# Nine early two-layer tiles as seven block products, with their sums held in SBUF

### What does this kernel compute?

```python
def _ggc(x, adj, W, wih, whh, bih, bhh):
    m = adj @ (x @ W)
    gi = m @ wih.T + bih
    gh = x @ whh.T + bhh
    i_r, i_z, i_n = jnp.split(gi, 3, axis=-1)
    h_r, h_z, h_n = jnp.split(gh, 3, axis=-1)
    r = jax.nn.sigmoid(i_r + h_r)
    z = jax.nn.sigmoid(i_z + h_z)
    n = jnp.tanh(i_n + r * h_n)
    return (1.0 - z) * n + z * x
h = jnp.maximum(_layernorm(x, axis=-1), 0.0)
h = jax.nn.relu(_ggc(h, adj, W1, wih1, whh1, bih1, bhh1))
x = x + jax.nn.relu(_ggc(h, adj, W2, wih2, whh2, bih2, bhh2))   # x: (8192, 64)
```

### What does the change do?

Twelve tiles are visited early instead of fourteen: (10,0), (11,0) and (12,0) still as sixteen products, nine tiles of rows 13 to 15 and columns 0 to 2 as seven block products in PSUM banks `low`. VectorE copies or adds each result to sums in SBUF (`acc2` and `kept_more`), and in the row's own turn it adds the PSUM result to them before the join. Tiles (11,1) and (12,1) are visited in turns 11 and 12 with the rest of their rows. GpSimd's change of column j no longer waits for the sevens of that column. The layer-0 transposes are issued two blocks at a visit, at eight visits of turn 0. `ln_stat` shares storage with `rz_first`.

```diff
-    ROOM = {"one": 2, "two": 2, "fore": 3, "both": 3}
+    ROOM = {"one": 2, "two": 2, "fore": 3, "both": 3, "seven": 2}
-    H0_BEHIND = 3
+    H0_AT = [5, 7, 9, 10, 11, 12, 13, 14]
...
-    FORE_AT[1] = [(6,(15,0)),(7,(14,0)),(8,(13,0)),(9,(12,0)),(10,(11,0)),(11,(10,0))]
-    FORE_AT[2] = [(6,(15,1)),(7,(14,1)),(9,(13,1)),(11,(12,1)),(13,(11,1))]
-    FORE_AT[3] = [(6, (15, 2)), (7, (14, 2)), (10, (13, 2))]
-    EARLY = [tile for places in FORE_AT for place, tile in places]
-    FORE_ROWS = sorted({tile[0] for tile in EARLY})
+    FORE_AT[1] = [(6, (12, 0)), (7, (11, 0)), (8, (10, 0))]
+
+    KEPT_ROWS = [13, 14, 15]
+    SEVEN_AT = [[] for t in range(NB + 1)]
+    SEVEN_AT[1] = [(10, (15, 0)), (13, (14, 0)), (16, (13, 0))]
+    SEVEN_AT[2] = [(7, (15, 1)), (9, (14, 1)), (12, (13, 1))]
+    SEVEN_AT[3] = [(7, (15, 2)), (9, (14, 2)), (11, (13, 2))]
+    FORES = [tile for places in FORE_AT for place, tile in places]
+    SEVENS = [tile for places in SEVEN_AT for place, tile in places]
+    EARLY = FORES + SEVENS
+    FORE_ROWS = sorted({tile[0] for tile in FORES})
...
+        ln_stat = rz_first[:, 0, 0:3 * NB * C].rearrange("p (r n) -> p r n", r=3)
+
+        kept_more = sb("kept_more", [P, len(KEPT_ROWS), BLK])
...
+        def row_sums(t):
+            return (acc2[:, t], kept_more[:, KEPT_ROWS.index(t)]) if t in KEPT_ROWS else low
...
                 pool.wait_ge(tile_done, max(n for tile, n in number.items() if tile[0] == 1 and tile[2] == j
-                                            and (tile[1] <= j or tile[1:3] in EARLY)))
+                                            and (tile[1] <= j or tile[1:3] in FORES)))
...
+            def seven_product(turn, i, j):
+
+                if turn >= 2:
+                    pe.wait_ge(low_kept, turn - 1)
+                if SEVENS.index((i, j)) >= 1:
+                    pe.wait_ge(seven_kept, SEVENS.index((i, j)))
+                seven_products(i, j, True)
+
             def both_product(t, j):
                 opens = (t, j - 1) in EARLY or j == 0
+                if opens and t >= 2:
+                    pe.wait_ge(low_kept, t - 1)
+                if opens and t < NB and SEVEN_AT[t]:
+                    pe.wait_ge(seven_kept, 1 + SEVENS.index(SEVEN_AT[t][-1][1]))
+                seven_products(t, j, opens)
+
+            def seven_products(t, j, opens):
                 m = double_at[t, j]
-                if t >= 2 and opens:
-                    pe.wait_ge(low_kept, t - 1)
...
+            def turn_h0s(n):
+                if n in H0_AT:
+                    turn_h0(2 * H0_AT.index(n))
+                    turn_h0(2 * H0_AT.index(n) + 1)
...
-                act.activation(joint[:, :], low[0][:, S_PART], ACT.Copy).then_inc(right_moved, 1)
+                if t in KEPT_ROWS:
+                    act.wait_ge(kept_added, KEPT_ROWS.index(t) + 1)
+                act.activation(joint[:, :], row_sums(t)[0][:, S_PART], ACT.Copy).then_inc(right_moved, 1)
...
+            def keep_sevens(i, j):
+                f, (first, second) = SEVENS.index((i, j)), row_sums(i)
+                dve.wait_ge(tile_done, number[1, i, j])
+                if j == 0:
+                    dve.tensor_copy(first, low[0][:, :])
+                    dve.tensor_copy(second, low[1][:, :]).then_inc(seven_kept, 1)
+                else:
+                    dve.wait_ge(seven_kept, f)
+                    dve.tensor_tensor(first, low[0][:, :], first, ALU.add)
+                    dve.tensor_tensor(second, low[1][:, :], second, ALU.add).then_inc(seven_kept, 1)
+
+            def add_kept(t):
+                first, second = row_sums(t)
+                dve.wait_ge(tile_done, number[1, t, t - 1])
+                dve.wait_ge(seven_kept, len(SEVENS))
+                dve.tensor_tensor(first, low[0][:, :], first, ALU.add)
+                dve.tensor_tensor(second, low[1][:, :], second, ALU.add).then_inc(kept_added, 1)
+                dve.wait_ge(kept_added, KEPT_ROWS.index(t) + 1)
+
             def join_messages(t):
+                bank0, bank1 = row_sums(t)
+                if t in KEPT_ROWS:
+                    add_kept(t)
...
-                if t not in FORE_ROWS:
+                if t in KEPT_ROWS:
+                    dve.tensor_tensor(part2[:, S_PART], joint[:, :], row_sums(t)[1][:, S_PART], ALU.subtract)\
+                        .then_inc(low_kept, 1)
+                elif t not in FORE_ROWS:
```

### What does the profiler show before the change?

The page is one execution under the profiler, slowest core; times in us unless marked ns, Lnnn a source line. Parts: engine busy times, 40 slices in busy tenths (PEclk is TensorE's granted clock), DMA queues, the critical chain, the costliest instruction groups (busy, mean ns, idle before and its releaser), DMA issues.

```text
span 931.2 us, 14628 instructions
## 1 busy us (share of the span) xinstructions
PE 906.3 (97%) x5988; PEld 415.2 (45%) x5988; DVE 600.1 (64%) x924; ACT 109.9 (12%) x244; POOL 250.9 (27%) x324
## 2 busy tenths in 40 slices
PE   4899999999999999999999999999999999999997
PEld 1233334343444444445453544536455364563433
DVE  6212324355364757577695868879688798887777
ACT  2220100101001010000101000010100101003544
POOL 2201002032131414133241313324143252541232
PEclk9999999999999999999999999999999999999999
DMA  9999999999999999999999999999999999899994
GB/s 363 421 421 421 421 422 420 420 421 420 421 420 421 414 420 403 423 398 404 414 389 422 364 424 386 401 421 364 424 372 403 422 377 399 341 400 422 390 394 151
DMA packets 53491, 371.44 MB, mean 399 GB/s; under 512 B 5936, under 2 KB 8240, under 8 KB 8624
## 3 DMA queue, kind: packets, MB, share of 16 engines
q1 hardware_dynamic: 53424, 370.50, 97.9%
HBM read 368.38 MB, written 2.10 MB: 398 GB/s over the span
## 4 chain that ended last, share of the span: by engine, by line
PE 86%; DMA 11%; DVE 1%; issue 1%; ACT 0%; POOL 0%; SPq 0%; DVEq 0%; ACTq 0%
PE low L462 34%; PE late L432 23%; PE up L432 20%; DMA ring<-adj_tiles 11%; PE late L486 5%; PE hr_ps L522 1%; PE hr_ps L516 1%; PE iz_ps L516 1%; PE up L516 1%; PE hr_ps L544 0%; PE up L522 0%; DVE acc L742 0%; DVE sums L758 0%; DVE ring L755 0%; POOL mix_first L396 0%
## 5 line engine op out<-in xcount | busy, mean ns | idle before, releaser
L432 PE MATMUL up<-ring,y 128*64 128x512 f32 x728 | 169.2, 601 | 16.4 <-DMA ring<-adj_tiles 16.2
L432 PE MATMUL late<-ring,y 128*64 128x512 f32 (+1 forms) x752 | 167.6, 582 | 0.0
L742 DVE TENSOR_TENSOR acc<-late,acc 128x512 f32<-128x512 f32 x136 | 93.6, 688 | 100.8 <-PE late L432 50.5
L462 PE MATMUL low<-ring,terms 128*64 128x256 f32 x848 | 154.6, 379 | 0.0
L385 POOL TENSOR_TENSOR terms<-y 128x256 f32<-128x256 f32 x106 | 92.7, 875 | 187.1 <-PE low L462 186.0
L753 DVE TENSOR_TENSOR sums<-ring 128x512 f32<-128x512 f32 x106 | 109.9, 1037 | 46.6 <-DMA ring<-adj_tiles 25.9
L462 PE MATMUL low<-ring,y 128*64 128x256 f32 x848 | 109.5, 379 | 0.0
L462 PE MATMUL low<-sums,y 128*64 128x256 f32 x848 | 109.5, 379 | 0.0
L462 PEld LDWEIGHTS low<-ring,terms 128*64 128x64 f32 x848 | 88.5, 137 | 46.1
L462 PE MATMUL low<-sums,terms 128*64 128x256 f32 x424 | 108.8, 379 | 0.0
L432 PEld LDWEIGHTS up<-ring,y 128*64 128x64 f32 x728 | 50.4, 138 | 111.2 <-issue 102.1
(11 more groups left out here) (122 smaller groups left out, 661.1 us busy)
## 6 DMA issues: line engine op xcount, KB each, us to landing
ring<-adj_tiles SPq DMA_DIRECT2D x302, 1024.0 KB, 11.9
hold<-adj_tiles SPq DMA_DIRECT2D x45, 1024.0 KB, 12.3
hold<-x_feat SPq DMA_DIRECT2D x2, 1024.0 KB, 9.9
out_feat<-hold SPq DMA_DIRECT2D x15, 128.0 KB, 6.8
hs<-x_tok SPq DMA_DIRECT2D x1, 1024.0 KB, 10.9
hs<-x_tok SPq DMA_DIRECT2D x1, 512.0 KB, 4.3
hs<-x_tok SPq DMA_DIRECT2D x1, 384.0 KB, 16.8
cst<-consts SPq DMA_DIRECT2D x1, 326.0 KB, 12.9
```

Source lines behind the costliest of these rows:

```text
L432: last = pe.matmul(acc[half, :] if part is None else by_halves(acc[half, 0:HB]), st[:, c, cols], columns, start=first and c < 2, stop=True ...
L462: return pe.matmul(low[bank][half, part], st, moving, start=first, stop=True, skip_group_check=True)
L742: dve.tensor_tensor(acc2[:, row, :], late[g % 2][:, :], acc2[:, row, :], ALU.add).then_inc(late_added, 1)
```

### How long did it take before?

| what | value |
|---|---|
| time, median of 3 | 933.45 us (933.36 to 933.81) |
| profiled execution | 932.99 us, span 931.2 us |
| TensorE matmul (PE) busy | 906.3 us, 97% of the span |
| VectorE (DVE) busy | 600.1 us, 64% |
| GpSimd (POOL) busy | 250.9 us, 27% |
| ScalarE (ACT) busy | 109.9 us, 12% |
| DMA | 371.44 MB, mean 399 GB/s |
| chain that ended last | PE 86%, DMA 11%, DVE 1%, issue 1% |

### What was expected?

The prediction took the load queue beside TensorE as the limit in turns 1 to 3, and TensorE in turns 11 and 12. Terms -5.3 - 1.2 + 6.0 + 0.6, near zero, gave 933.6 us, range 931.2 to 936.2.

### Did it help?

Run time stayed within half a per cent, up by 0.21%.

The changed kernel takes 935.07 us (median of 16 runs, 934.4 to 936.02) against 932.88 us for the kernel before on the same chips (16 runs, 932.01 to 933.81): ratio 1.0021, 95% interval 1.0014 to 1.0027. It is slower by 2.2 us, small but clear of the noise. The profiled spans differ by 932.8 - 931.2 = 1.6 us, and that is what the traces can place.

A forecast was written before the change was run, and what follows sets the result against it.

The forecast's parts named there:

- the early gain: Less early TensorE work, limited by the load queue: 5.3 us gained in turn 2, 1.2 us in turn 3.
- the payback: Turns 11 and 12, where TensorE is the limit: tiles (11,1) and (12,1) give back 2 x 3.02 = 6.0 us.
- the loss at the end: End of turn 15: two more VectorE adds and one fewer in the join, some 0.6 us showing.
- The transposes of turn 0: Turn 0: the paired transposes lie under loads, with no term in the sum.
- The way to the slower side: Early sevens wait for block sums and kept sums, early gain mostly lost: near 936.5 us; slower had chance 0.32.

### Why the kernel became 2.2 us slower where almost no change was forecast

I had forecast 933.6 us, range 931.2 to 936.2, with "no change" (within 0.2%) as the likeliest outcome at 0.46 and slower at 0.32. The measured 935.07 lies inside the range, but the change costs 2.2 us (0.21%) where the sum had 0.1. The number looks nearer than the sum was: the 933.6 stood on a time before of 933.45, which came out at 932.88 over more runs, and two errors cancelled in part. In the traces the early gain was 2.25 us smaller than counted (4.25 against 6.5), while the payback was 0.89 us smaller too (5.11 against 6.0) and the loss at the end 0.18 us larger. The terms were the right ones; the early gain was mis-sized.

**The main cause.** The change moves two tiles, (11,1) and (12,1), from a stretch where the loads set the pace to one where TensorE does. The kernel before with this move alone took 934.51 us against 932.84: measured at the first sigmoid behind each turn's gate products ("the gates"), it is 4.23 us ahead from turn 6 and pays 5.79 us back in turns 11 and 12. The changed kernel shows the same pair, 4.25 us gained and 5.11 paid. The nine seven-product tiles, which were to help, add nothing to the early gain that lasts: at turn 6 the gates start at 295.89 us with them and at 295.90 us without. Together with 0.78 us at the end of turn 15 the sum is +1.64 us, the 1.6 us by which the profiled spans differ. The other half microsecond between the medians is not placed by one trace of each; the changed kernel's profiled execution (934.65 us) was 0.42 us under its median.

**The step that failed: the early gain.** I had taken 5.3 us from turn 2 (52.8 us less 19 loads of 2.49 us, which is in fact 5.5) and 1.2 us from turn 3, 6.5 in all. Turn 2 gave 5.71 us: its own gates are 0.32 us late, the next ones 5.39 us early. But turn 3 gave nothing and turns 3 and 4 took 1.14 us back, so 4.25 us was left. I had set work against loads turn by turn. The load queue is one for all turns, it is full through the whole stretch (419 to 422 GB/s in every window from 60 to 300 us, before and changed), and the change takes two loads out of it. My estimate from the measured rate is therefore 2 x 2.49 = 4.98 us for all early savings together, and turn 3's 1.2 us could not come on top. (With 4.98 in place of 6.5 the sum is +1.6 us. That it meets the traces is partly chance, since the gain and the payback were each some 0.8 us smaller.) The tiles do land about that much earlier, whatever TensorE saves. A block sum of turn 5 that starts as its tile lands, in the kernel before, in the changed kernel and with the move alone (in brackets VectorE's wait for the tile):

```profile
263.62 0.69 DVE L753 TENSOR_TENSOR sums<-ring 128x512 f32<-128x512 f32 x1 [2.86 <-DMA ring<-adj_tiles]
...
258.97 0.69 DVE L788 TENSOR_TENSOR sums<-ring 128x512 f32<-128x512 f32 x1 [2.47 <-DMA ring<-adj_tiles]
...
259.05 1.03 DVE L753 TENSOR_TENSOR sums<-ring 128x512 f32<-128x512 f32 x1 [3.82 <-DMA ring<-adj_tiles]
```

That is 4.65 and 4.57 us earlier. TensorE can be further ahead for a while (6.46 us at turn 3 with the move alone), but not for long.

How the limit reaches TensorE was not in the forecast either. In turns 3 to 5 it comes through VectorE, whose block sums need the whole tile. In turn 3 of the changed kernel VectorE stood 6.73 us before a landing, and a finished layer-2 product on a held tile (a due product) waited behind it for its add, which held TensorE for 1.38 us, and for 0.55 us more in turn 4. The Trainium skill (PSUM — Partial Sum Buffer, section "Engine vs sequencer instructions") says that the queues of ScalarE, VectorE and GpSimd are strictly first in, first out. The trace agrees: the add starts at 174.39 us, behind the block sums of 173.18 and 173.79, though its product had been done for more than 2 us.

**That it is the loads.** With half of 33 tiles not loaded in turns 1 to 3 the changed kernel took 925.0 us and the kernel before 928.99 us. The whole cut then came through, 11.3 us at turn 6, and TensorE's waits on VectorE in this stretch went with VectorE's waits for landings (33.8 us down to 0.9). What stays open is the last 0.7 us between 4.98 and 4.25, and how it divides between the landings and VectorE's order. With every block sum of turns 3 to 5 put behind the adds, the gates of turn 4 did come 6.60 us early, but TensorE now waited for the block sums, the lead at turn 6 was 3.02 us, and the kernel took 935.69 us. So the order can lose more, and no order tried gained.

**The payback of the moved tiles: right, with a part that was not seen.** I had 2 x 3.02 = 6.0 us. Where no other wait was in play it was 6.05. In the changed kernel it was 5.11, since the kernel before loses 0.47 us in each of turns 11 and 12, where TensorE waits for a VectorE add at a due product, and these losses went away; with the two tiles left in turn 2 they went away too and the two turns became 0.94 us shorter. They also went away in the kernel before with half loads in turns 1 to 3, which changes nothing in turns 11 and 12 but when they come. The changed kernel with row 15's early tiles as sixteen products lost 0.93 us in turn 11 again and paid 6.04 us. So these losses depend on timing that nothing in the change aims at: that they went was luck for the changed kernel.

**The end of turn 15: right.** I had 0.6 us, from two more VectorE adds and one fewer on the path to the last gates; it was 0.78. With row 15 back to sixteen products the time from the gates of turn 15 to those of turn 16 was 57.30 us again, as in the kernel before, from 58.08. In the changed kernel's timeline the two adds of 0.69 us stand between the last block product and the join:

```profile
837.02 0.69 DVE L813 TENSOR_TENSOR acc<-low,acc 128x512 f32<-128x512 f32 x1 [1.37 <-PE low L492]
837.63 0.68 DVE L814 TENSOR_TENSOR kept_more<-low,kept_more 128x512 f32<-128x512 f32 x1
838.42 0.42 ACT L685 ACTIVATE joint<-acc 128x256 f32<-128x256 f32 x1 [45.59 <-DVE kept_more L814]
...
842.72 0.65 PE L546 MATMUL hr_ps<-cat_pair,cst 128*64 128x256 f32 x4 [0.59 <-issue]
```

**The transposes of turn 0: no sign against it.** I had said that two blocks a visit cost nothing under the loads; no run changes them alone. The gates of turn 2 are 0.32 us later, but 0.25 us later too with the move alone, which keeps the old transposes, and the due products of turn 2 start at 122.91 us against 122.89.

**The way to the slower side.** I had named it: the early seven-product tiles wait for their block sums and for the sums of the tile before to be kept in SBUF, for a time near 936.5 us (just outside my own range). The waits for the kept sums are in the trace, 1.17 us of TensorE in turn 1 and 1.23 and 1.02 us in turn 2. They cost about what these tiles were to save, and at turn 3 the changed kernel is 1.07 us behind the one with the move alone. But by turn 6 nothing is left of this, since the loads hold both. With the two tiles left in turn 2 the sevens made the gates of turn 5 0.63 us later, and that kernel took 933.59 us against 932.84. So they are a small part of the loss, and not the main one.

### What carries over to other kernels?

Before cutting work, count the loads that leave the same stretch, over the whole of it and not turn by turn: what is cut beyond them is lost (here two loads, 4.98 us, against 6.5 counted), and what is moved out is paid at full price wherever the engine has no idle time. A gain that brings a stretch exactly to its load rate should be taken at a discount, since engines that need a whole tile first then wait for landings, and whatever is queued behind them waits too (4.25 us was left). A ladder of one recurring instruction per turn, before against after, shows in three lines where time was won and lost, when shares of busy time (97% in both) show nothing.

### What was not expected of the hardware?

A block sum on VectorE (tensor_tensor, 128x512, all operands in SBUF) takes 0.69 us when GpSimd is idle and up to 1.22 us while GpSimd computes. In the changed kernel's timeline:

```profile
131.18 1.01 POOL L402 TENSOR_TENSOR terms<-y 128x256 f32<-128x256 f32 x1 [6.58 <-PE low L492]
131.52 1.22 DVE L790 TENSOR_TENSOR ring<-ring 128x512 f32<-128x512 f32 x1
...
139.12 0.68 DVE L790 TENSOR_TENSOR ring<-ring 128x512 f32<-128x512 f32 x1
```

GpSimd's terms next to it take 0.73 us alone and 1.01 us here. The Trainium skill (GPSIMD Engine Reference, section "1. Specifications") says that GpSimd shares its SBUF interfaces with VectorE and contends with instructions that have two SBUF inputs; the trace agrees, at 1.22 against 0.69 us. So the mean durations of the page that I had summed to 3.4 us for four sums are a mix of both: without GpSimd beside them four sums take about 2.7 us.
